# Retention attention by prefix states or by chunk scores, in one layer with a routed expert block

### What does this kernel compute?

```python
# x: (16, 256, 128) f32; 16 heads of 8 channels; 16 experts of width 64, the best 2 per token
def attention(x):                        # x is the layer-normed input
    Q, K, V = (einsum('bsd,hud->bshu', x, W) for W in (WQ, WK, WV))
    Q, K = xpos_rotate(Q), xpos_rotate(K)            # pairs of channels turned by an angle of the position
    QK = einsum('bihd,bjhd->bhij', Q, K)
    D = where(i >= j, scale[h] ** (i - j), 0)        # decay of each head, no softmax
    R = einsum('bhij,bjhd->bihd', QK * D, V)
    return group_norm(R, gamma, beta, heads=16) @ WO

def experts(x):
    combine = softmax over the top 2 of x @ router.T + bias
    hidden = silu(x @ gate_k) * (x @ up_k)           # every expert k is computed for every token
    return sum_k combine_k * (hidden_k @ down_k) + shared(x)

x = x + layernorm(attention(layernorm(x)))
x = x + layernorm(experts(layernorm(x)))
```

### Which lines change?

Queries and keys now come out of the projection with channels on the partitions, once plain and once from weights with the pairs of channels swapped, so that one product with a table and one sum turn them. The table is spread over the heads by a TensorE product (`spread_table`). The 128 tokens of a block are two chunks of 64. `meet` multiplies keys and queries in array tiles of 32 rows and 64 columns; the queries are first copied into four slots, each with the channels of one head in four kept (`widen`). `mask` drops pairs with a later key, three groups of a block on VectorE and one on GpSimd after a copy by ScalarE; `follow` multiplies the scores with the values (`spread_v` puts them, with their decay, into a wide tile) in tiles of 64 rows and 32 columns. What comes from earlier chunks is carried by K-V states (`sum_kv`, `mask_kv`, `carry`): three in all, two of them made by the first block. The group norm is done with channels on the partitions: squares are summed per head by a product, and the roots are spread back by another. `outer`, `prefix`, `apply`, `reduce`, `inter` and the four token-wise tables are gone. Seven full-size zero products replace the small early ones, there are fewer later, and the orders of all engines are new.

```diff
--- before.py
+++ after.py
-HALVES = 2
-HH = H // HALVES
-KV = HH * DH * DH
-OUTER_ON_DVE = ((0, 0, 1),)
+CHUNKS = 2
+CH = P // CHUNKS
+ROWS = 32
+GROUPS = P // ROWS
+SLOTS = ROWS // DH
+SPAN = P + DH
 KEYS, QUERIES = 0, 1
-SUM_ON_PE = ()
+MASK_ON_POOL = ((0, 3), (1, 3),)
+SLOT_ON_DVE = ((0, 0), (0, 1))
 ROOT_ON_ACT = (("y", 0), ("ln2", 0), ("y2", B - 1))
-TABLE_ON_DVE = ((0, 0), (0, 1))
...
-        warm.0 warm.0 warm_rows.0 warm_columns.0 centre_wk centre_wv project.0.0 centre_wq project_v.0 project.0.1
-        project_v.1 project.1.0 sum_kv prefix.0.0.0 prefix.0.0.1 project.1.1 prefix.0.1.0 centre_wo prefix.0.1.1
-        warm.2 warm.2 warm.2 warm.2 turn_q prefix.1.0.0 prefix.1.0.1 prefix.1.1.0 turn_ret.0.0 inter project_out.0.0 prefix.1.1.1 turn_ret.0.1
-        warm.1 warm.1 project_out.0.1 warm_rows.1 warm_columns.1 warm_rows.1 warm_columns.1 warm.1 warm.1 warm.1 warm.1 warm.1 warm.1 warm.1 turn_xm.0.0 turn_xm.0.1
-        warm.1 warm.1 warm.1 route.0 turn_ret.1.0 gate.0.0 turn_ret.1.1 up.0.0 up.0.1 gate.0.1 gate.0.2
...
+        warm.2 warm.2 warm.2 warm.2 warm.2 warm.2 warm.2 centre_w.1 spread_table.0 centre_wv project.0.1 centre_w.0
+        project_v.0 project.0.0 spread_table.1 centre_wo project.1.1 turn_k.0 meet.0 sum_kv.0 project.1.0
+        project_beta.0.1 carry.0 project_v.1 follow.0 turn_k.1 add_eps.0 head_var.0 sum_kv.1 project_beta.0.0
+        spread_rstd.0 meet.1 project_out.0.0 warm.1 project_out.0.1 warm.1 warm.1 project_beta.1.1 warm.1 carry.1
+        follow.1 add_eps.1 warm.1 warm.1 warm.1 head_var.1 turn_xm.0.0 turn_xm.0.1 warm.1 project_beta.1.0
+        spread_rstd.1 route.0 gate.0.0 project_out.1.0 up.0.0 project_out.1.1 gate.0.1 up.0.1 gate.0.2 turn_comb.0
...
+            def sum_kv(b):
+                pe.wait_ge(sems["kt_sb"], b + 1)
+                pe.wait_ge(sems["v_wide_done"], upto("v_wide_done", b))
+                for r in range(R):
+                    m = mm(kv_ps[b][:, tile(r)], k_tok[b][0:CH, r, :], in_slots(b, r)[0:CH], start=True, stop=True)
+                if b == 0:
+                    for r in range(R):
+                        m = mm(kv_ps[2][:, tile(r)], k_tok[0][:, r, :], in_slots(0, r), start=True, stop=True)
+                m.then_inc(sems["kv_ps"], 1)
+            def meet(b):
+                pe.wait_ge(*slots_wide(b, "dve"))
+                pe.wait_ge(*slots_wide(b, "act"))
+                pe.wait_ge(sems["k_done"], b + 1)
+                if b == 0:
+                    pe.wait_ge(sems["v_sb"], R)
+                else:
+                    pe.wait_ge(sems["kv_late"], 1)
+                for r in range(R):
+                    for g in range(GROUPS):
+                        for c in range(CHUNKS):
+                            m = mm(banks[b][g][rows(c, CH), r * SLOTS * CH:(r + 1) * SLOTS * CH],
+                                   k_t[b][rows(g, ROWS), r, rows(c, CH)], q_wide[b][rows(g, ROWS), r, :, rows(c, CH)],
+                                   start=True, stop=True)
+                        if r == R - 1:
+                            m.then_inc(sems["s_ps"], 1)
+            def carry(b):
+                pe.wait_ge(sems["kv_late" if b else "kv_done"], 1)
+                for g in range(CHUNKS):
+                    pe.wait_ge(*scores_read(b, g))
+                for c, n in ((1, 0),) if b == 0 else ((0, 2), (1, 2), (1, 1)):
+                    for r in range(R):
+                        mm(banks[b][c][:, r * CH:(r + 1) * CH], kv_in[n][:, r, :], q_t[b][:, r, rows(c, CH)],
+                           start=(r == 0 and n != 1), stop=False, skip_group_check=True)
+            def follow(b):
+                for g in range(GROUPS):
+                    pe.wait_ge(*masked(b, g))
+                for r in range(R):
+                    for s in range(SLOTS):
+                        for g in range(GROUPS):
+                            for c in range(CHUNKS):
+                                m = mm(banks[b][c][rows(g, ROWS), r * CH:(r + 1) * CH],
+                                       v_wide[b][rows(c, CH), r, s * P + g * ROWS:s * P + (g + 1) * ROWS],
+                                       met[b][rows(c, CH), g, (r * SLOTS + s) * CH:(r * SLOTS + s + 1) * CH],
+                                       start=(b == 0 and c == 0 and r == 0 and s == 0), stop=(s == SLOTS - 1),
+                                       skip_group_check=True)
+                m.then_inc(sems["ret_ps"], 1)
...
+            def spread_rstd(b):
+                pe.wait_ge(sems["gnw_done"], b + 1)
+                pe.wait_ge(sems["ret_sb"], b + 1)
+                for r in range(R):
+                    m = mm(banks[b][0][:, tile(r)], gn_w[b][:, r, :], ident[:, :],
+                           start=True, stop=True)
+                m.then_inc(sems["rstd_ps"], 1)
...
+                tt(turned[n][b][:, :, :, :], banks[b][n].rearrange("p (c r t) -> p c r t", c=2, r=R),
+                   rot[b][:, :, :].unsqueeze(2).broadcast_to([P, 2, R, P]), ALU.mult
+                   ).then_inc(sems["q_ab" if n == QUERIES else "k_ab"], 1)
...
+            def mask(b, g):
+                dve.wait_ge(sems["s_ps"], upto("s_ps", b, g + 1))
+                dve.wait_ge(sems["const_causal"], 2)
+                tt(met[b][:, g, :].rearrange("p (n t) -> p n t", t=CH), banks[b][g].rearrange("p (n t) -> p n t", t=CH),
+                   causal[:, :].unsqueeze(1).broadcast_to([P, R * SLOTS, CH]), ALU.mult).then_inc(sems["mask_dve"], 1)
...
+            def scale_ret(b):
+                dve.wait_ge(sems["rstd_ps"], b + 1)
+                dve.wait_ge(sems["ret_sb"], b + 1)
+                tt(ret_t[b][:, :, :], banks[b][0][:, 0:R * P].rearrange("p (r t) -> p r t", r=R), ret_raw[b][:, :, :],
+                   ALU.mult).then_inc(sems["ret_done"], 1)
...
+            def spread_v(b, r):
+                pool.wait_ge(sems["vwide_ready"], b + 1)
                 pool.wait_ge(sems["v_sb"], upto("v_sb", b, r + 1))
-                outer(nc.gpsimd, b, r, h, v[b][:, r, :]).then_inc(sems["outer_pool"], 1)
+                decay = decays[:, b, 0, :].rearrange("p (g s) -> p g s", s=SLOTS)
+                tt(in_slots(b, r), v[b][:, r, :].rearrange("p (g s v) -> p g s v", g=GROUPS, s=SLOTS),
+                   decay.unsqueeze(3).broadcast_to([P, GROUPS, SLOTS, DH]), ALU.mult).then_inc(sems["v_wide_done"], 1)
...
+            def mask_pool(b, g):
+                pool.wait_ge(*scores_read(b, g))
+                pool.wait_ge(sems["const_causal"], 2)
+                tt(met[b][:, g, :].rearrange("p (n t) -> p n t", t=CH), met_raw[b][:, g, :].rearrange("p (n t) -> p n t", t=CH),
+                   causal[:, :].unsqueeze(1).broadcast_to([P, R * SLOTS, CH]), ALU.mult).then_inc(sems["mask_pool"], 1)
...
```

More of the change, by code:

```diff
@@ L56, in constants @@
     scale = (1.0 - 2.0 ** (-5.0 - np.arange(H))).astype(np.float64)
[L59 to L65, removed]
+    both = np.zeros((2, DH, S))
+    both[0, 0::2] = cos.T
+    both[0, 1::2] = cos.T
+    both[1, 0::2] = -sin.T
+    both[1, 1::2] = sin.T
+    turns = np.zeros((DH, P + B * 2 * P))
+    turns[:, 0:P] = np.tile(np.eye(DH), H)
+    turns[:, P:] = both.reshape(2, DH, B, P).transpose(1, 2, 0, 3).reshape(DH, -1)
+    from_middle = scale[None, :] ** (S // 2 - np.arange(S)[:, None])
+    decay = np.stack([from_middle, from_middle ** 2], axis=1)
     def by_row(a):
@@ L107 @@
[L107 to L111, removed]
@@ L122 @@
[L122 to L125, removed]
+        tables make_ident pads clear_wide.0 make_heads clear_wide.1 make_upto head_eps_pool.0 spread_v.0.0
@@ L153, in pb @@
             return ctx.enter_context(nc.psum_tensor(name, [P, 512], fp32))
+        turns8 = sb("turns8", [DH, P + B * 2 * P])
         first = sb("first", [P, 2 * D + R * P])
-        wk_in, wv_in = first[:, 0:D], first[:, D:2 * D]
+        wqk_in = (first[:, 0:D], first[:, D:2 * D])
         widths = dict(SMALL)
@@ L160, in build @@
         second = sb("second", [P, D + R * D + sum(widths.values())])
-        wq_in = second[:, 0:D]
+        wv_in = second[:, 0:D]
         third = sb("third", [P, 2 * R * D + D])
         wo_in = third[:, 2 * R * D:]
-        rot = sb("rot", [P, B, 2, 2, D])
+        rot = each("rot", B, [P, 2, P])
         ones = sb("ones", [P, P])
@@ L167, in build @@
         centre = sb("centre", [P, P])
+        causal = sb("causal", [P, CH])
         upto_now = sb("upto_now", [P, P])
         same_head = sb("same_head", [P, P])
-        aff, count, rbias, turns, decays = (second[:, starts[n]:starts[n] + widths[n]] for n, _ in SMALL)
+        aff, count, rbias, slot, decays = (second[:, starts[n]:starts[n] + widths[n]] for n, _ in SMALL)
+        decays = decays.rearrange("p (b n h) -> p b n h", b=B, n=2)
         g_in = sb("g_in", [P, E + UNITS * P])
@@ L196, in build @@
         v = each("v", B, [P, R, D])
[L197 to L205, removed]
-        gn_sq = each("gn_sq", B, [P, R, D])
-        gn_v, gn_y, gn_s = (each(n, B, [P, R * H]) for n in ("gn_v", "gn_y", "gn_s"))
```

(182 more changed lines are left out.)

432 lines of the change are left out of this document (172 added, 260 removed).

### Where does the old version spend its time?

The page is one execution under the profiler, slowest core; times in us unless marked ns, Lnnn a source line. Parts: engine busy times, 40 slices in busy tenths (PEclk is TensorE's granted clock), DMA queues, the critical chain, the costliest instruction groups (busy, mean ns, idle before and its releaser), DMA issues.

```text
span 58.4 us, 1252 instructions; the slowest of 8 cores (57.7 to 58.4 us)
## 1 busy us (share of the span) xinstructions
PE 51.9 (89%) x370; PEld 44.2 (76%) x370; DVE 38.8 (66%) x125; ACT 31.6 (54%) x99; POOL 37.6 (64%) x65
## 2 busy tenths in 40 slices
PE   1969999999989999997999999999999999999200
PEld 2727999855743656696899989999999999999100
DVE  0255899969999899999782836392052553395940
ACT  4501151260730889863977998578654564692400
POOL 5899117998999990591006777886949658973000
PEclk9999999999999999999999999999999999999999
DMA  0699998930000000000000000000000000000022
GB/s 0 185 276 175 229 257 265 284 129 0 0 0 0 0 0 17 0 0 0 6 0 0 0 0 11 6 0 0 0 0 0 0 0 11 0 0 0 6 84 90
DMA packets 1158, 2.97 MB, mean 51 GB/s; under 512 B 128, under 2 KB 384, under 8 KB 1152
## 3 DMA queue, kind: packets, MB, share of 16 engines
q1 hardware_dynamic: 1152, 2.89, 17.8%
HBM read 2.63 MB, written 0.26 MB: 50 GB/s over the span
## 4 chain that ended last, share of the span: by engine, by line
PE 59%; DVE 24%; issue 6%; POOL 5%; DVEq 1%; ACT 0%; POOLq 0%
PE state L624 7%; DVE qs L897 5%; PE state L556 4%; PE state L557 4%; PE state L613 4%; PE state L558 4%; PE bank_k L468 4%; PE bank_v L624 3%; DVE ret_sb L911 3%; PE state L489 3%; POOL centre L1057 3%; PE bank_m L624 2%; PE bank_q L556 2%; PE bank_k L556 2%; DVE xm L952 2%
## 5 line engine op out<-in xcount | busy, mean ns | idle before, releaser
L765 ACT ACTIVATE cbc<-state 128x256 f32<-128x256 f32 x16 | 6.2, 385 | 5.6 <-PE state L613 5.6
L790 POOL TENSOR_TENSOR kv<-qk,v 128x512 f32<-128x512 f32 x7 | 7.4, 1078 | 2.6 <-ACT v L662 2.5
L489 PE MATMUL state<-kv,upto_now 128*128 128x512 f32 x16 | 7.7, 593 | 0.0
L1170 POOL TENSOR_TENSOR hid<-part,cbc 128x256 f32<-128x256 f32 x8 | 5.8, 733 | 1.8 <-DVE part L1006 0.8
L1170 POOL TENSOR_TENSOR part<-sil,cbc 128x256 f32<-128x256 f32 x8 | 5.8, 737 | 1.6 <-ACT cbc L765 1.0
L1006 DVE TENSOR_TENSOR hid<-state,part 128x256 f32<-128x256 f32 x8 | 3.2, 421 | 4.8 <-PE state L558 3.1
L624 PE MATMUL state<-w_down,hid 128*128 128x128 f32 x36 | 5.8, 278 | 0.0
L556 PE MATMUL state<-xm_hi,w_up 128*128 128x256 f32 x18 | 5.7, 318 | 0.0
L613 PE MATMUL state<-comb_t,sel 128*128 128x256 f32 x16 | 5.4, 337 | 0.0
L897 DVE TENSOR_TENSOR qs<-state,qk 128x1024 f32<-128x1024 f32 x4 | 4.9, 1214 | 0.6 <-PE state L489 0.6
L557 PE MATMUL state<-xm_hi,w_up 128*128 128x256 f32 x18 | 5.1, 281 | 0.0
(11 more groups left out here) (203 smaller groups left out, 165.3 us busy)
## 6 DMA issues: line engine op xcount, KB each, us to landing
g_in<-in_gates SPq DMA_DIRECT2D x1, 584.0 KB, 8.0
u_in<-in_ups SPq DMA_DIRECT2D x1, 576.0 KB, 9.1
w_down<-in_downs SPq DMA_DIRECT2D x1, 576.0 KB, 10.2
third<-in_third SPq DMA_DIRECT2D x1, 320.0 KB, 5.9
second<-in_second SPq DMA_DIRECT2D x1, 257.0 KB, 3.1
first<-in_first SPq DMA_DIRECT2D x1, 256.0 KB, 3.0
result<-x SPq DMA_DIRECT2D x2, 128.0 KB, 1.9
```

What stands on the lines that cost most here:

```text
L489: mm(state[r][:, half(h)], upto_now[:, :], kv[b][r][h][:, :], start=True, stop=True).then_inc(sems["pre_ps"], 1)
L765: activate(cbc[j][:, :], bank_c[:, 0:N], Copy).then_inc(sems["cbc_done"], 1)
L790: return engine.tensor_tensor(kv[b][r][h][:, :].rearrange("p (h v u) -> p h v u", v=DH, u=DH), k.unsqueeze(2).broadcast_to([P, HH, DH, DH] ...
L1170: tt(dst[:, :], other[:, :], cbc[n - 1][:, :], ALU.mult).then_inc(weight_used(b, n)[0], 1)
```

### How fast was the old version?

| what | before |
|---|---|
| median of 3 runs | 60.56 us (60.47 to 61.54) |
| profiled execution | 60.41 us, span 58.4 us |
| TensorE busy, 0 to 28.1 us / 28.1 to 53.8 us | 25.64 of 28.10 us / 25.67 of 25.70 us |
| VectorE busy, 4.3 to 10.5 / 10.5 to 21.1 / 21.1 to 28.1 us | 5.30 of 6.20 / 9.84 of 10.60 / 7.00 of 7.00 us |
| GpSimd busy, same stretches | 3.35 / 10.44 / 3.19 us |
| ScalarE busy, same stretches | 1.41 / 5.09 / 5.11 us |
| last loads landed, by the DMA row of the page | about slice 9 of 40, 13 us |

### What did the forecast say?

VectorE was taken to bound attention, TensorE the stretch from 28.1 to 53.8 us. VectorE's 3 to 4 us less, about 2 us returned and 0.5 us from quicker pace made the router 1.5 us earlier: 59.0 us, range 57.2 to 61.0.

### What happened to the run time?

New time over old: 1.040, so slower.

The changed kernel takes 62.93 us (median of 4 runs, 62.76 to 63.52; a fifth took 62.83) where the kernel before, on the same chip, takes 60.62 us (60.47 to 61.54): the ratio is 1.040, 95% interval [1.0325, 1.0476]. It is slower by 2.3 us. The profiled execution took 63.52 us with a span of 61.5 us.

A forecast was written before the change was run, and what follows sets the result against it.

The forecast's parts named there:

- the gain that was forecast: Whole kernel: the router starts 1.5 us earlier, net, and the time moves by what the attention half gains.
- VectorE loses 3 to 4 us of work: Attention half: `apply` products, reductions and half-width work leave VectorE, rotations, masks and sums come; 3 to 4 us less.
- the small tiles overlap: Attention on TensorE: `meet`, 16 products, takes 1 to 2 us and `follow`, 64 products, 2 to 4 us per block.
- The danger I named for the other side: Small tiles of `meet` and `follow` hardly overlap; the chain to the router grows by 2 us; slower by over 2%: 0.15.
- full-size zero products bring the full pace sooner: Early projections on TensorE run at half pace; full-size zero products from the start are worth about 0.5 us.
- longer hand-overs return 2 us of VectorE's gain: Attention chain: more hand-overs, and second-block `meet` ahead of the first output projection, return about 2 us of the gain.
- the expert half stays as it was: From the first router product, 28.08 us, to 53.8 us TensorE is the limit, with nearly the same products after the change.
- The sentence on the slower side: Tiles hardly overlap, or TensorE awaiting masks falls to half pace: router chain 2 us longer, 62.5 us; slower chance 0.15.

### Why was the prediction wrong?

The prediction said 59.0 us, from 57.2 to 61.0 us, and the changed kernel took 62.93 us against 60.62 us. The main cause of the slowdown is TensorE's clock in the first 10 us, together with a chain that no longer hides it. In the profiled execution four of the eight cores stay at 1.2 GHz until 9.7 to 10.5 us while the others are at 2.4 GHz by 6 us. A late core starts the scores (keys by queries) 2.3 us later than an early one, the router 2.3 us later (30.32 against 28.00 us), and ends 2.3 us later (60.8 against 58.5 us). Each of the five runs had one to four such cores, and the slowest core is the metric. The early cores, at 58.4 to 58.9 us, are up to 0.5 us behind the slowest of the kernel before (58.4 us), so the late rise is about 2 us of the loss, and the gain that was forecast is missing on all cores.

Two runs changed the opening alone. With the first table product, which reads 8 of 128 rows, moved behind the query projection, all cores rose by 7.3 us and no span was over 59.7 us in the profiled execution. The kernel took 61.7 to 62.2 us in three of four runs (64.0 us in the fourth, with one core at a mean clock of 0.972), against 60.15 us of the kernel before on that chip. Only part of the 2 us came back, since that order starts the scores 1 us later than on the early cores. With the old small opening products put back seven of eight cores rose late and had 60.5 to 61.8 us.

Step by step:

- That VectorE loses 3 to 4 us of work: the sign was right and the size too small. Its busy time from 4.3 to 28.1 us fell from 22.1 to 16.3 us, by 5.9 us. I had priced each of four rotations at 1024 elements and 1.2 us; one has 512 and took 0.69 us, which makes 2.1 us of the difference. A mask took 0.68 us, as forecast.
- That the small tiles overlap, with 1 to 2 us for the scores and 2 to 4 us for the value products of a block: the overlap was right. The scores took 1.1 us and the value products 1.5 us, less than the range given. The danger I named for the other side, tiles that hardly overlap, did not come.
- That full-size zero products bring the full pace sooner, worth about 0.5 us: this failed. They did so on part of the cores (about 4.7 us where the kernel before had 8 to 10.8 us) and not on the others (9.7 to 10.5 us). A mean gain over cores is none for a metric that is the slowest core. The price was off too: the first 14 us are a chain of projections on TensorE, in which the difference is 2.3 us. In the kernel before the same seven products gained only 0.5 us (59.99 against 60.47 us). There the value projection then waited 0.54 us for VectorE on one core; that VectorE and GpSimd take up the rest is an argument.
- That longer hand-overs return 2 us of VectorE's gain and the router starts 1.5 us earlier: this failed even on the cores with an early rise, 27.9 to 28.5 us against 27.5 to 28.1 us. All of the 5.9 us went back, and not 2. I took VectorE's freed time for the gain and did not hold TensorE's new work against the room it had. Without zero products its work from 4.3 to 28.1 us went from 16.7 to 20.7 us, and the engine is busy 23.6 of 23.8 us on an early core, so it became the queue that all others wait in. That this is what holds the early cores is read from the busy times and not shown by a run. Taking the transposes of the first block's rows out of that queue's tail moved them 0.9 us up and the router 0.4 us, and block 1 came late for it: 63.4 us in all.
- That the expert half stays as it was: right within 0.4 us. From the first router product to the end it takes 30.1 to 30.3 us before and 30.4 to 30.5 us after.
- The sentence on the slower side gave 62.5 us by a fall back to half pace while TensorE waits for masks. The figure is near by luck and the mechanism is another: in the profiled execution of the changed kernel nothing falls, the rise comes late.

The late group wanders: in five runs the cores at 60.8 us and more were a different set each time. The Trainium skill, "TensorE: Matmul & The Clock Gate", section "What's actually happening", says that the clock goes by how busy the engine has been recently. The same section of the Trainium skill has the point of the rise vary by about half a microsecond. The trace agrees that it varies and not on the size, and the measurement decides: within one execution some cores rose by 6 us and others at 9.7 to 10.5 us.

Open are the falls of the clock once all cores rise early. With the table product over all 128 rows each core had risen by 6.2 us, and yet the kernel took 64.0 us: all cores stopped for 0.6 to 1.2 us in the value products (scores by values), and three fell to a granted clock near 0.5 for some microseconds. The stop comes at the same count of instructions in all four versions that have it, and ends 1.2 to 1.6 us after a packet of instructions has landed, so late instructions are its likely cause; no run changed when that packet starts by itself. So I can say that the late rise sets which core is slowest, and not that an early rise alone would bring the kernel under the one before; no version tried did.

### What carries over to other kernels?

Before moving work from a full engine to another, take the fillers out of the other's busy time and see what room is left; a TensorE that looks 97% busy may have a quarter of it free, and a change can eat just that. In a program on all cores judge anything that starts with TensorE's pace by the spread between cores, and look at the duration of equal products core by core. In this kernel it helped to keep a nearly empty product out of the opening stretch; where that can't be had, keep the early chain one that can bear half pace. A kernel of many short instructions can also run into the loading of its instructions once it is fast early, so look for stops at a fixed count of instructions.

### What did the runs show that I had not expected?

- The granted clock of the profile does not show the late rise: it reads 1.00 on a late core from 4.3 to 9.7 us, where equal products take 1.91 instead of 1.03 us. The durations show it.
- One product over 8 rows, 1.2 us long, made a difference by its place: with it behind the first query projection, or over 128 rows with 120 of them zero, all eight cores rose by 7.3 and by 6.2 us.
- Making the early part 3 us faster on the late cores brought a stop with no semaphore behind it (0.6 to 1.2 us on all eight cores) and granted clocks of 0.50 to 0.52 for 6 us on one core, at the price of 3 us of span.
- The stop falls behind the 211th matmul instruction of TensorE in four versions, whatever the time, and ends 1.2 to 1.6 us after a packet of instructions has landed.
- The old opening in the changed kernel gave twice a single core at 66.3 us with a mean clock of 0.95, 5 us behind its neighbours.
